# Two of a strip's three slots in one load, and two FFN weights issued behind the rows

### What is the reference?

```python
# x: (8, 512, 256), all float32; four layers, each conditioned on cond_256
x = _L0(x)   # RMS norm, gated FF of 1024, down projection with quantised weights, + x
x = _L1(x)   # adapter whose weights are generated from cond (two 32768 x 64 products), + x
# _L2: attention of 16 heads of 16, then SwiGLU of 1024
q, k, v = split(h @ W_q.T), split(h @ W_k.T), split(h @ W_v.T)
attn = softmax(0.25 * einsum('bnqd,bnkd->bnqk', q, k))
x = x + a_alpha * (einsum('bnqk,bnkd->bnqd', attn, v) ... @ W_o.T)
x = x + f_alpha * ((silu(g @ gate_w.T) * (g @ hidden_w.T)) @ out_w.T + out_b)
x = _L3(x)   # layer norm and a tanh bias from cond
```

### Which lines change?

`k`'s parts are stored in turned order (low first, high second), `q`'s as before. Slots 0 and 2 of a strip are then the two stored parts in order, for q (high, low) and for k (low, high), and one load with a row step of 2 fills both; a second load with a row step of 4 fills slot 1, which for both holds the high part. A half takes 8 loads instead of 12, with the same bytes. k's slots now hold low, high, high where they held high, low, high, and q's slots high, high, low are as they were, so k's low and high parts meet the same q parts in another order. The waits on the loads count 4, 4 and 8 instead of 6, 6 and 12. Two FFN weights, `hid` and `out`, are issued behind the second half's rows and ahead of the first rows of maxima; `gate` stays where it was.

```diff
--- before.py
+++ after.py
@@ -35,7 +35,8 @@
 AUG = 32
 NC2 = NH // 2
 SLOTS = 3
-SLOT_PARTS = {"q": (0, 0, 1), "k": (0, 1, 0)}
+SLOT_PARTS = {"q": (0, 0, 1), "k": (0, 1, 1)}
+HI = {"q": 0, "k": 1}
 STRIP = 64
 PITCH = 4
 MAX_ROW = SLOTS
@@ -316,10 +317,11 @@
         def load_rows(queue, n, m):
 
             c0, c1 = (m * NC2 // 2, (m + 1) * NC2 // 2) if m else (SPREAD_PAIRS, NC2 // 2)
-            for slot, part in enumerate(SLOT_PARTS[n]):
-                heads = parts[n][:, part].rearrange("(c s r) q -> s r c q", s=2, r=DH)
+            both = parts[n].rearrange("(c s r) p q -> s (r p) c q", s=2, r=DH)
+            high = parts[n][:, HI[n]].rearrange("(c s r) q -> s r c q", s=2, r=DH)
+            for heads, slot, step in ((both, 0, PITCH // 2), (high, 1, PITCH)):
                 for s in range(2):
-                    rows = slice(STRIP * s + slot, STRIP * (s + 1), PITCH)
+                    rows = slice(STRIP * s + slot, STRIP * (s + 1), step)
                     dst = qpad[rows, 2 * c0 + s:2 * c1:2] if n == "q" else kring[rows, c0:c1]
                     queue.dma_start(dst.bitcast(F32), heads[s][:, c0:c1]) \
                         .then_inc(S["ring1" if m else f"{n}0_ring"], 16)
@@ -352,8 +354,7 @@
             load(raw_w["o"][:], dram["woT"], "wo_loaded")
 
             sp.wait_ge(S["gen_ps"], NCHUNK)
-            for n in ("gate", "hid", "out"):
-                load(fw_raw[n][:], dram[f"{n}_wT"], f"{n}_loaded")
+            load(fw_raw["gate"][:], dram["gate_wT"], "gate_loaded")
 
             sp.wait_ge(S["qk_lo"], 2)
             store_parts(sp, "k", 0)
@@ -368,6 +369,8 @@
             sp.wait_ge(S["stored1"], 32)
             for n in "qk":
                 load_rows(sp, n, 1)
+            for n in POOL_FFN:
+                load(fw_raw[n][:], dram[f"{n}_wT"], f"{n}_loaded")
 
             for i, c in enumerate(ROW_PAIRS):
                 sp.wait_ge(S["mrow"], i + 1)
@@ -571,7 +574,7 @@
 
             for i, (n, m) in enumerate(QK):
                 act.wait_ge(S["qk_f"], i + 1)
-                f(stage[n, m][:, 0], tn[:, i % 2], ACT.Identity, bias=pv(bqk, 2 * "qk".index(n) + m)) \
+                f(stage[n, m][:, HI[n]], tn[:, i % 2], ACT.Identity, bias=pv(bqk, 2 * "qk".index(n) + m)) \
                     .then_inc(S["qk_hi"], 1)
                 if i == 1:
                     act.wait_ge(S["qk_lo"], 1)
@@ -896,7 +899,7 @@
             def low_qk(i):
                 n, m = QK[i]
                 dve.wait_ge(S["qk_hi"], i + 1)
-                stt(stage[n, m][:, 1], tn[:, i % 2], pv(bqk, 2 * "qk".index(n) + m), stage[n, m][:, 0].bitcast(F32),
+                stt(stage[n, m][:, 1 - HI[n]], tn[:, i % 2], pv(bqk, 2 * "qk".index(n) + m), stage[n, m][:, HI[n]].bitcast(F32),
                     ALU.add, ALU.subtract).then_inc(S["qk_lo"], 1)
 
             def scaled_rows(i):
@@ -1305,10 +1308,10 @@
                     if (hd, qt) == (3, 0):
                         pe.wait_ge(S["rows_first"], 5)
                     if (hd, qt) == (2 * SPREAD_PAIRS, 0):
-                        pe.wait_ge(S["q0_ring"], 6 * 16)
-                        pe.wait_ge(S["k0_ring"], 6 * 16)
+                        pe.wait_ge(S["q0_ring"], 4 * 16)
+                        pe.wait_ge(S["k0_ring"], 4 * 16)
                     if (hd, qt) == (NH // 2, 0):
-                        pe.wait_ge(S["ring1"], 12 * 16)
+                        pe.wait_ge(S["ring1"], 8 * 16)
                     max_scores(hd, qt)
 
             set_out_rows(0)
```

### What does the profiler show before the change?

One profiled execution on the slowest core, in us unless ns is written; L12 is line 12 of the kernel. 1 busy time (PEld: TensorE's weight loads), 2 busy tenths in 40 slices (PEclk: granted clock), 3 DMA queues, 4 the chain that ended last, 5 costly groups with the idle time before them and its releaser, 6 DMA issues.

```text
span 211.1 us, 3075 instructions; the slowest of 8 cores (205.8 to 211.1 us)
## 1 busy us (share of the span) xinstructions
PE 183.2 (87%) x1138; PEld 124.2 (59%) x1138; DVE 138.1 (65%) x294; ACT 98.9 (47%) x152; POOL 61.6 (29%) x68
## 2 busy tenths in 40 slices
PE   4979999998895688895998998979897999999990
PEld 1467655565532145584765445443487999999850
DVE  0678996918648335897688779660157787887552
ACT  2465222211411115374298558758973764355442
POOL 4303000010236508654403993994160000000000
PEclk9999999999999999999699999999999999999999
DMA  4999999999999659924572000000000000000002
GB/s 110 270 317 371 332 335 329 356 338 349 338 340 341 208 188 251 359 66 130 197 198 63 2 1 4 0 1 1 3 0 0 3 0 3 2 2 3 0 0 101
DMA packets 7808, 31.21 MB, mean 148 GB/s; under 512 B 1344, under 2 KB 2032, under 8 KB 5232
## 3 DMA queue, kind: packets, MB, share of 16 engines
q1 hardware_dynamic: 7360, 29.95, 43.2%
q10 hardware_dynamic: 432, 1.05, 1.6%
HBM read 28.35 MB, written 2.62 MB: 147 GB/s over the span
## 4 chain that ended last, share of the span: by engine, by line
PE 53%; DMA 16%; DVE 10%; ACT 8%; SPq 7%; issue 2%; POOL 1%; POOLq 1%; ACTq 0%; DVEq 0%
PE pair L1024 17%; SPq L324 7%; DMA chunk<-in_gen_w 6%; PE pair L1261 6%; PE pair L1247 5%; PE gate_ps L1024 4%; PE val_ps L1024 4%; PE pair L1240 4%; PE gen_down_ps L1055 4%; DMA up_raw<-in_up_wT 4%; DMA q_parts<-q_stage 3%; PE y_ps L1105 2%; DMA k_parts<-k_stage 2%; DMA kring<-k_parts 2%; ACT pbuf L494 1%
## 5 line engine op out<-in xcount | busy, mean ns | idle before, releaser
L931 DVE TENSOR_REDUCE mx<-pair 128x1 f32<-128x512 f32 x64 | 41.1, 686 | 11.4 <-PE pair L1240 11.1
L494 ACT ACTIVATE pbuf<-pair 128x1024 f32<-128x1024 f32 x32 | 31.9, 1021 | 19.2 <-PE pair L1247 10.8
L1240 PE MATMUL pair<-kring,qpad 128*128 128x512 f32 x64 | 24.8, 435 | 5.4 <-DMA kring<-k_parts 3.5
L1247 PE MATMUL pair<-qpad,kring 128*128 128x512 f32 x64 | 20.9, 417 | 1.1 <-ACT pbuf L494 1.1
L1240 PEld LDWEIGHTS pair<-kring,qpad 128*128 128x128 f32 x64 | 12.3, 194 | 15.2 <-DVE mx L931 5.3
L1261 PE MATMUL pair<-pbuf,vaug 128*32 128x512 f32 (+1 forms) x160 | 15.4, 512 | 0.0
L1247 PEld LDWEIGHTS pair<-qpad,kring 128*128 128x128 f32 x64 | 11.6, 193 | 6.1 <-ACT pbuf L494 3.3
L1055 PE MATMUL gen_down_ps<-chunk,cond 128*32 128x512 f32 x96 | 12.6, 603 | 1.6 <-DMA chunk<-in_gen_w 1.6
L494 ACT ACTIVATE p_hi<-pf 128x256 fp32r<-128x256 f32 x16 | 6.7, 418 | 12.1 <-DVE pf L706 12.1
L494 ACT ACTIVATE qT<-qT_ps 128x1024 bf16<-128x1024 bf16 x4 | 4.1, 1018 | 17.3 <-PE qT_ps L1095 17.3
L390 POOL TENSOR_TENSOR rows_lo<-xres,rows_hi 128x256 fp32r<-128x256 f32 x3 | 2.0, 679 | 34.8 <-DVE rows_hi L787 34.8
(11 more groups left out here) (249 smaller groups left out, 461.4 us busy)
## 6 DMA issues: line engine op xcount, KB each, us to landing
chunk<-in_gen_w SPq DMA_DIRECT2D x16, 1024.0 KB, 18.8
up_raw<-in_up_wT SPq DMA_DIRECT2D x4, 512.0 KB, 9.2
down_raw<-in_down_wT SPq DMA_DIRECT2D x1, 1024.0 KB, 13.4
fgate_raw<-in_gate_wT SPq DMA_DIRECT2D x1, 1024.0 KB, 6.7
fhid_raw<-in_hid_wT SPq DMA_DIRECT2D x1, 1024.0 KB, 10.4
fout_raw<-in_out_wT SPq DMA_DIRECT2D x1, 1024.0 KB, 12.5
k_parts<-k_stage SPq DMA_DIRECT2D x2, 512.0 KB, 4.7
qpad<-q_parts SPq DMA_DIRECT2D x6, 128.0 KB, 3.0
```

Source lines behind the costliest of these rows:

```text
L494: return nc.scalar.activation(out, in_, fn, **kw)
L931: v.tensor_reduce(mx[:, n:n + 1], mx_bank((hd, qt)), AX, ALU.max).then_inc(S["mx"], 1)
L1240: mm(mx_bank((hd, qt)), qpad[:, hd, qt * P:(qt + 1) * P], kring[:, hd // 2, :], start=True, stop=True) \
L1247: ins = mm(st_ps[kt % 2][:, hd % 2], kring[:, c, kt * P:(kt + 1) * P], qpad[:, hd, :], start=True, stop=not by_diag)
```

### How fast was the old version?

| what | value |
|---|---|
| median of 3 runs | 213.09 us (212.62 to 213.73) |
| profiled execution: time / span of its slowest core (core 0) | 212.91 / 211.1 us |
| spans of cores 0 to 7 | 211.1, 210.3, 205.8, 209.3, 208.6, 207.1, 205.9, 210.3 us |
| core 4: wait of TensorE for the rows of the second half | 0.97 us |
| TensorE / VectorE / ScalarE / GpSimd busy, core 0 | 87% / 65% / 47% / 29% |
| granted clock, core 0: 98.0 to 100.6 / 100.6 to 104.7 / 104.7 to 113.6 us | 1.00 / 0.60 / 0.99 |
| TensorE busy of 113.6 to 151.0 us, core 0 | 34.58 of 37.40 us |
| `gate` / `hid` / `out` weights, 1,024 KB each: issued at; issue to landing | 74.60 / 74.97 / 75.44 us; 6.7 / 10.4 / 12.5 us |
| store of q's first half (ScalarE's queue): issued at; to landing | 84.36 us; 5.82 us |
| GpSimd's first use of `hid` / `out` | 121.50 / 135.31 us |

### What happened to the run time?

Run time went up by 2.8%.

The changed kernel takes 218.88 us (median of 4 runs, 218.61 to 219.75) where the kernel before takes 213.07 us: the ratio is 1.0277, with a 95% interval of 1.0237 to 1.0316. It is slower by 2.8%. The profiled execution took 219.75 us, with a span of 217.8 us on core 6, now the slowest; every core lost, 1.8 to 11.9 us in span.

The account below looks back on a forecast made before the run. TensorE, over 90% busy, was taken as held by rows from DRAM, then by pair 2's wait. Core 4 loses 2 to 3 us, ending near 211; with 1.8 us between span and time, 214.0 us, within 210.0 to 216.5.

Parts of the forecast that it names:

- The rows' side: shares of time saved by fewer issues: SyncE's loads of q and k rows: four fewer issues per half, 0.63 us each, save 2.5 us twice.
- a sooner store of q and k: Without hid and out ahead of them, the stores of q and k land perhaps 2 us sooner.
- Rows of both halves before TensorE wants them: Both halves' rows arrive before TensorE needs them, through near 105 us; pair 2 could start near 109 us instead of 114.
- The row of maxima behind the weights: Pair 2's row stands behind 2 MB of weights until about 112.5 us; TensorE idles 3 to 4 us on all cores.
- SyncE's queue serves in order: A load behind others in SyncE's queue lands after them, as 512 KB issued behind a chunk did; this delays pair 2's maxima.
- A low clock after the wait: After pair 2's wait, TensorE's lower granted clock adds 1 to 2 us on some core.
- core 4 end near 211 us: Core 4's span, 208.6 us before, loses 2 to 3 us, while core 0 gains about 1 us.

### Why the direction was right and the time wrong

The main cause of the outcome is that the row of maxima of head pair 2, two loads of 2 KB for which TensorE's scores wait, was put behind 2 MB of weights: it lands 7.2 to 11.5 us after its second load's issue, all eight cores stand 4.5 to 6.1 us, and TensorE's clock is then at the lower of its two levels for some microseconds. With the weights moved one step further, behind that row, it landed in 1.6 to 1.7 us and the kernel took 212.27 us (ratio 0.9940); with the weights' move alone and the old loads, 220.5 us (1.0348); with the joint loads alone, 211.25 us (0.9902).

- **The rows' side: shares of time saved by fewer issues.** The rows are the parts of q and k that come back from DRAM. The prediction had 2.5 us less of issue in each half, and a sooner store of q and k once two weights no longer move ahead of it. Both came: four loads are issued in 2.54 us where six took 3.79, the store of q's first half lands after 2.6 to 2.8 us where it took 2.9 to 5.8, and the wait for the first half's rows, up to 2.55 us before, is gone from every core.
- **Rows of both halves before TensorE wants them: missed for the second half.** On seven of eight cores those rows still end a wait, of 0.37 to 2.07 us, and of 5.58 us on core 6, whose last rows landed only at 113.4 us, 10.9 us after the last load's issue. This is the step that failed first, and it moved the next one: the prediction had the rows through near 105 us, and they were through at 107.4 to 110.8 us on the other seven cores. It took the time saved in issuing for time saved in landing. That held for the first half: with the joint loads alone its rows were in 7.5 to 8.1 us after the first issue, where they took 9.8 to 10.3 us before. The second half has twice the bytes, and its rows took 8.9 to 10.3 us where they took 9.4 to 10.5. They are no longer bound by their issue: 1.5 MB in about 5.1 us of issue would be some 300 GB/s; core 6 moved 156 to 210 GB/s from 98 to 107.5 us, with its DMA engines full from 103. Weights close behind them make it worse: in the changed kernel the second half took 10.6 to 12.4 us on seven cores and 15.4 on core 6; with both weights one step later 9.0 to 9.9, and no core waited for the rows; with one close behind 10.8 to 13.2, and seven cores waited 2.6 to 3.2 us. (With the weights in their old place, where the stores of q and k meet them, three cores waited 1.1 to 1.9.) Why core 6 took it worst isn't settled.
- **The row of maxima behind the weights: right in kind, too small.** The prediction had the weights through at about 112.5 us, 7 to 8 us behind the rows, and a wait of 3 to 4 us. The last weight landed at 113.6 to 115.9 us on seven cores and at 118.25 us on core 6, and the waits were 4.5 to 6.1. That is only 4.9 to 6.4 us behind each core's last rows, so it is the late rows, rather than the 7 to 8 us, that made the term too small, though rows and weights moved in part at the same time. (The three weights took 13.3 us together before, from 74.60 to 87.94 us; the prediction has 12.9.) On core 6 most of the bytes had moved by 113.5 us, but a load is in only when its last part is, and the last of `out`'s sixteen parts landed 3.3 us behind the fifteenth. With one weight instead of two the waits were 0 to 2.5 us.
- **"SyncE's queue serves in order": half of the mechanism.** The row of maxima landed within 0.6 us of the last weight on every core. But put on ScalarE's queue it still took 5.6 to 7.0 us, and the kernel 216.48 us (1.0162), so the other queue took back less than half of the loss. The Trainium skill, page "DMA: Bandwidth & Descriptors", section "Queues, rings and completion order", says that the two queues are rings on the same 16 engines, each of which takes a ring's descriptors in order, and that an increment of a semaphore lands only after that engine's earlier writes, across its queues. The traces agree: in one queue each part of core 6's row landed 0.18 or 0.36 us behind a part of `out`, and on the other queue the row still landed only 0.8 to 3.3 us before `out`.
- **A low clock after the wait: on every core, not on some.** The prediction had 1 to 2 us on some core. On core 6 the granted clock was 0.52 for 4.90 us, 2.35 us lost; from 113.5 to 118.7 us it was 0.50 on seven cores and 0.65 on core 1.
- **The sum.** 214.0 us (210.0 to 216.5) was forecast, as slower; 218.88 was measured. The prediction had core 4 end near 211 us in span. It ended at 215.7: 2.07 us of wait for rows that was to be nothing, 4.90 us for the maxima, and about 3 us at the low clock (an estimate: from 113.5 to 123.6 us, 2.50 us of work at 0.50 and 4.90 us at 0.65). Core 6, which nothing had marked out before (205.9 us), took both waits, 5.58 and 4.48 us, and the low clock, and ended at 217.8.

### What carries over to other kernels?

Before a bulk transfer is moved behind something, look at the next small load that will be issued after it and at who waits for that: here it landed with the bulk, and on another queue 0.8 to 3.3 us before it. Move the bulk behind the small load, or to where the next one has slack; here one step in the program was worth 3%. And when issues are merged, compare the bytes per microsecond of issue with what the DMA engines move: past that point 2.5 us less of issue made the second half's rows, from first issue to last landing, only some 0.3 us shorter here.

### What was not expected of the hardware?

- A load can wait for a straggler while the DMA engines as a whole are nearly idle: on core 6 the row of maxima landed at 118.65 us although from 113.5 us the 16 engines were busy a tenth of the time, at 40 GB/s. The last of each weight's sixteen parts came 3.3 to 3.4 us behind the fifteenth.
- Loads ahead in a queue were slower where others followed close behind: the two 128 KB loads of k's second half, the last of the rows, took 4.4 to 5.7 us to land (mean of the two, core by core) with no weight issued right behind them (the weights in their old place, or one step later), 5.8 to 7.1 with one weight, and 5.5 to 8.1 with two. How much of this is the core's own engines and how much the memory that eight cores read at once wasn't tried.
